# Message passing over 106,250 sorted edges: keys made in two parts, the node product moved into the finishes, superblocks of 46 groups, 45 batches counted and 24 gathered

### Which function is being tuned?

```python
h = jnp.maximum(_layernorm(x, axis=-1), 0.0)          # x: 6250 x 128
agg_src  = segment_sum(h[src], dst, num_segments=6250)  # 106,250 edges, sorted by dst
agg_edge = segment_sum(edge_attr_128, dst, num_segments=6250)
out = x + relu(concatenate([h, agg_src, agg_edge], axis=1) @ W.T + b)
```

### What does the change do?

The windows of the first 128 groups are waited for, made into keys and turned by themselves, and the loop begins with them; GpSimd converts rows and sources between the first pair of window gathers and the other twelve. The keys of the other six pieces are made in ticks 12 to 15 and turned in ticks 17 to 20. The offsets of the rows are made after the keys of the first piece, no longer in the fifth chunk of the layer norm. The second clearing of `agg` goes ahead of the layer norm. The turned h is kept in `hx` (ReLU applied), and its product with W1 becomes a third product of each finish; VectorE adds the bias there. Superblocks have 46 groups, so there are 18 for 824 groups instead of 17 for 816; the last has 42. One batch goes from gathering to counting. W2 is 104 columns. The first item (a batch of edges or gathered rows) comes at tick 14 instead of 3, the first gathered one at 16 instead of 10. Small loads go from ScalarE's queue to SyncE's, and the checks that end in `wrong` come later.

```diff
-    W1, W2 = 32, 128
+    W1, W2 = 32, 104
-    SBG = 48
+    SBG = 46
-    NSB = 17
-    GROUPS = NSB * SBG
+    GROUPS = 824
+    NSB = -(-GROUPS // SBG)
-    COUNT_BATCHES = 44
+    COUNT_BATCHES = 45
...
-        ITEM_AT[10 if g == 0 else 6 + (PAIRS - 10) * g // (GATHERS - 1)] = ("g", COUNT_BATCHES + g)
+        ITEM_AT[16 + (PAIRS - 20) * g // (GATHERS - 1)] = ("g", COUNT_BATCHES + g)
-        t = 3 + n * (PAIRS - 6) // (FULL + 1)
+        t = 14 + n * (PAIRS - 17) // (FULL + 1)
...
             pool.wait_ge(s_start, 1)
             for c in range(GCH):
-                gather(win_d[:, c, :], from_dst, start_i[:, c:c + 1], s_wind)
-                gather(win_s[:, c, :], from_src, start_i[:, c:c + 1], s_wins)
+                rest = int(c > 0)
+                gather(win_d[:, c, :], from_dst, start_i[:, c:c + 1], s_wind[rest])
+                gather(win_s[:, c, :], from_src, start_i[:, c:c + 1], s_wins[rest])
+                if c == 0:
+                    ...
...
             clear(0)
+            clear(1)
             deviation(0)
...
-                nc.scalar.activation(hT[:, k % 2, 0:n], half[k % 2][:, 0:n], ACT.Relu).then_inc(s_hTc, 1)
+                nc.scalar.activation(hx[:, c * CT + t0:c * CT + t1, :],
+                                     hbank[k % 3][:, 0:(t1 - t0) * P].rearrange("p (t f) -> p t f", f=P), ACT.Relu).then_inc(s_hTc, 1)
...
             low_part(CHUNKS - 1)
+            for part in range(4):
+                make_keys(0, 1, part)
+            rel_of_rows()
+            dve.wait_ge(s_keyT, 1)
+            copy_keys(0, 1, made, 0)
+            dve.wait_ge(s_keyc, 2)
+            group_onehots(0)
             take_bases()
-            make_keys()
-            dve.wait_ge(s_keyT, 1)
...
-                if 2 <= t < 2 + 2 * CHUNKS:
-                    node_part(t - 2)
...
+                if 12 <= t <= 15:
+                    make_keys(1, GCH, t - 12)
+                if t == 18:
+                    dve.wait_ge(s_keyT, 2)
+                    copy_keys(1, 5, half[0], 0)
+                    copy_keys(5, GCH, half[1], 0)
...
-                    nc.tensor.matmul(o, agg[:, 1, t * P:(t + 1) * P], wT[:, 1, :], start=True, stop=False)
+                    nc.tensor.matmul(o, hx[:, t, :], wT[:, 0, :], start=True, stop=False)
+                    nc.tensor.matmul(o, agg[:, 1, t * P:(t + 1) * P], wT[:, 1, :], start=False, stop=False)
                     last = nc.tensor.matmul(o, agg[:, 0, t * P:(t + 1) * P], wT[:, 2, :], start=False, stop=True)
...
-                if 1 <= t <= 2 * CHUNKS:
-                    product_h(t - 1)
                 if t < 2 * CHUNKS:
                     turn_h(t)
-                if t == 16:
+                if t == 17:
+                    ...
+                    turn_keys(1, GCH, lambda c: (half[0], (c - 1) * P) if c < 5 else (half[1], (c - 5) * P))
```

More of the change, by code:

```diff
@@ L48, in build @@
     HB = 4
-    SBG = 48
+    SBG = 46
     SBN = SBG * GN
-    NSB = 17
-    GROUPS = NSB * SBG
+    GROUPS = 824
+    NSB = -(-GROUPS // SBG)
+    SB_SIZE = [min(SBG, GROUPS - s * SBG) for s in range(NSB)]
     GCH = -(-GROUPS // P)
@@ L63, in build @@
     XR, GR = 2, 3
-    assert HB == 4 and 2 * KEYW <= 512 and GPAD * GN <= nodes and GATHERS <= P
+    assert HB == 4 and GROUPS % HB == 0 and 2 * KEYW <= 512 and GPAD * GN <= nodes and GATHERS <= P
     FT = edges // P
@@ L106, in build @@
     assert GATH_ORDER == list(range(COUNT_BATCHES, FULL + 1)) and len(EDGE_ORDER) == FULL + 1
-    SUM_AT = {}
+    SUM_AT, SUM_ADD_AT = {}, {}
     for s in range(NSB):
-        ticks = range(SBP * (s + 1) + 2, SBP * (s + 1) + SBP - 1) if s < NSB - 1 else range(PAIRS + 1, PAIRS + 3)
+        first = SBP * (s + 1) + 2
+        ticks = range(first, min(first + SBP - 3, PAIRS)) if s < NSB - 1 else range(PAIRS + 1, PAIRS + 3)
         for n, t in enumerate(ticks):
             SUM_AT[t] = (s, n * SUMS // len(ticks), (n + 1) * SUMS // len(ticks))
-    SUM_ADD_AT = {SBP * (s + 2) + 1 if s < NSB - 1 else PAIRS + 4: s for s in range(NSB)}
+        SUM_ADD_AT[min(SBP * (s + 2) + 1, PAIRS + 1) if s < NSB - 1 else PAIRS + 4] = s
     ITEM_ADD, SUM_ADD, n_add = {}, {}, 0
@@ L134, in needed @@
              if LOW_STEP * i - LOW_BACK < n1 and HIGH_STEP * i + LOW_BACK + W2 > n0]
-        return max(n + [SUM_ADD[s] for s in range(NSB) if s * SBN < n1 and (s + 1) * SBN > n0])
+        return max(n + [SUM_ADD[s] for s in range(NSB) if s * SBN < n1 and min((s + 1) * SBN, GROUPS * GN) > n0])
     FINAL_AT = {}
@@ L236, in build @@
         rows = rows_i.bitcast(F32)
-        hT = temporary(1, 2 * 4 * P).rearrange("p (a n) -> p a n", a=2)
-        seen_ok = temporary(1, GPAD // 2).bitcast(F16)
-        srcs_i = temporary(1, BATCH, I32)
+        win_d = temporary(1, GPAD, I32).rearrange("p (c e) -> p c e", c=GCH)
+        win_s = temporary(1, GPAD, I32).rearrange("p (c e) -> p c e", c=GCH)
+        tile_i = temporary(1, GPAD, I32).rearrange("p (c e) -> p c e", c=GCH)
+        beyond = temporary(1, (GCH - GMASK) * P).rearrange("p (c e) -> p c e", c=GCH - GMASK)
+        key_f = win_d.bitcast(F32)
+        lane_f = win_s.bitcast(F32)
+        srcs_i = temporary(0, BATCH, I32)
         srcs = srcs_i.bitcast(F32)
-        w_sb = temporary(1, 3 * P).rearrange("p (c f) -> p c f", c=3)
-        iota_i = temporary(1, 512, I32)
+        w_sb = temporary(0, 3 * P).rearrange("p (c f) -> p c f", c=3)
+        iota_i = temporary(0, 512, I32)
         near = temporary(0, GPAD, I32).rearrange("p (c e) -> p c e", c=GCH)
         near_lt = temporary(0, GPAD).rearrange("p (c e) -> p c e", c=GCH)
[L245 to L253, removed]
+        mod32_i = temporary(0, P, I32)
+        mod32 = temporary(0, P)
+        spread = temporary(0, P)
+        seen_ok = x_ring[:, 1, :, :].rearrange("p t f -> p (t f)").bitcast(F16)
         early = h16[:, TILES - 26:TILES, :, :].rearrange("p t a f -> p (t a f)")
@@ L525, in _ @@
             for c in range(GCH):
-                gather(win_d[:, c, :], from_dst, start_i[:, c:c + 1], s_wind)
-                gather(win_s[:, c, :], from_src, start_i[:, c:c + 1], s_wins)
+                rest = int(c > 0)
+                gather(win_d[:, c, :], from_dst, start_i[:, c:c + 1], s_wind[rest])
+                gather(win_s[:, c, :], from_src, start_i[:, c:c + 1], s_wins[rest])
+                if c == 0:
+                    pool.wait_ge(s_dst, 16)
+                    pool.tensor_copy(rows[0:FULL, :], rows_i[0:FULL, :]).then_inc(s_rowsf, 1)
+                    pool.wait_ge(s_src, 16)
+                    pool.tensor_copy(srcs[0:GATHERS, :], srcs_i[0:GATHERS, :]).then_inc(s_srcf, 1)
             pool.wait_ge(s_idx, 1)
@@ L616, in _ @@
                 high_part(c)
-                if c == 5:
-                    copy_rel()
             copy_idx()
-            clear(1)
             act.wait_ge(s_lanei, 1)
-            nc.scalar.copy(lane_f, win_s).then_inc(s_lanef, 1)
+            nc.scalar.copy(lane_f[:, 0, :], win_s[:, 0, :]).then_inc(s_lanef, 1)
             act.wait_ge(s_laneT, 1)
-            for a, (c0, c1) in enumerate(((0, 4), (4, GCH))):
-                nc.scalar.copy(lane[:, c0 * P:c1 * P], half[a][:, 0:(c1 - c0) * P]).then_inc(s_keyc, 1)
+            copy_lanes(0, 1, hbank[2], 0)
+            copy_rel()
             def copy_item(n):
@@ L647, in _ @@
                     copy_turned_h(t)
+                if t == 18:
+                    act.wait_ge(s_lanei, 2)
+                    nc.scalar.copy(lane_f[:, 1:GCH, :], win_s[:, 1:GCH, :]).then_inc(s_lanef, 1)
+                if t == 20:
+                    act.wait_ge(s_laneT, 2)
+                    copy_lanes(1, 5, half[0], 0)
+                    copy_lanes(5, GCH, half[1], 2 * P)
                 if t in ITEM_AT:
@@ L747, in find_starts @@
                 nc.vector.tensor_scalar(limit[:, :], start[:, :], -1.0, float(COUNTED), ALU.mult, ALU.add)
[L749 to L760, removed]
@@ new lines, in make_keys @@
+            def make_keys(c0, c1, part):
+                d, s, k, z = win_d[:, c0:c1, :], win_s[:, c0:c1, :], key_f[:, c0:c1, :], tile_i[:, c0:c1, :]
+                rest = int(c0 > 0)
+                if part == 0:
+                    dve.wait_ge(s_wins[rest], 16 * (c1 - c0))
+                    then(nc.vector.tensor_scalar(z, s, 7, None, ALU.arith_shift_right))
+                    nc.vector.tensor_scalar(s, s, P - 1, None, ALU.bitwise_and).then_inc(s_lanei, 1)
+                    if rest:
+                        then(nc.vector.tensor_tensor(beyond, iota[:, 0:P].unsqueeze(1).broadcast_to([P, GCH - GMASK, P]),
+                                                     limit[:, GMASK:GCH].unsqueeze(2).broadcast_to([P, GCH - GMASK, P]), ALU.is_ge))
+                elif part == 1:
+                    dve.wait_ge(s_wind[rest], 16 * (c1 - c0))
+                    then(nc.vector.tensor_tensor(k, d, first_node[:, c0:c1].unsqueeze(2).broadcast_to([P, c1 - c0, P]), ALU.subtract))
+                elif part == 2:
```

(128 more changed lines are left out.)

59 lines of the change are left out of this document (25 added, 34 removed).

### Where does the old version spend its time?

How to read it: one execution, slowest core, us unless ns; L and a number is a source line. 1 busy time by engine, 2 the same in 40 slices (tenths; PEclk the granted TensorE clock), 3 DMA queues, 4 the chain that set the end, 5 groups by cost and what they waited for, 6 DMA issues and landing times.

```text
span 501.9 us, 14020 instructions
## 1 busy us (share of the span) xinstructions
PE 425.3 (85%) x5380; PEld 352.9 (70%) x5380; DVE 365.4 (73%) x949; ACT 306.7 (61%) x594; POOL 360.3 (72%) x340
## 2 busy tenths in 40 slices
PE   0103078889999999999999999999999999999995
PEld 0102056658888887878787878787887878787894
DVE  5895458797878677777777787877777687877722
ACT  6758625476767657565675665566756565665620
POOL 2647677787778777877777777778777777787820
PEclk9999989999999999999999999999999999999999
DMA  8955313356667576667667668776676677657221
GB/s 216 255 167 146 95 55 111 112 166 220 192 182 231 177 219 215 208 200 215 199 202 220 183 177 251 210 215 171 216 237 181 192 222 211 218 174 212 59 60 28
DMA packets 74523, 90.61 MB, mean 181 GB/s; under 512 B 7687, under 2 KB 69192, under 8 KB 74455
## 3 DMA queue, kind: packets, MB, share of 16 engines
q1 hardware_dynamic: 63099, 68.21, 45.4%
q0 software_dynamic: 10720, 21.20, 14.6%
q10 hardware_dynamic: 636, 0.27, 0.3%
HBM read 83.24 MB, written 6.40 MB: 179 GB/s over the span
## 4 chain that ended last, share of the span: by engine, by line
PE 76%; DVE 11%; ACT 4%; issue 3%; POOL 2%; DMA 2%; DVEq 1%; SPq 0%; ACTq 0%
PE bank L1106 33%; PE bank L1137 18%; PE bank L1068 11%; PE bank L1096 5%; PE bank L1123 2%; POOL counts L509 2%; PE bank L1083 2%; PE bank L1124 2%; DVE hot L881 1%; ACT hx L580 1%; DMA gathered<-in_dst 1%; PE bank L1043 1%; DMA counts<-in_src,start_i 1%; ACT counts L644 1%; DVEq L856 1%
## 5 line engine op out<-in xcount | busy, mean ns | idle before, releaser
L509 POOL DMA_INDIRECT gathered<-h_dram,idx x300 | 325.1, 1084 | 94.9 <-issue 94.0
L644 ACT CAST counts<-bank 128x490 f16<-128x490 f32 x408 | 231.6, 573 | 77.2 <-PE bank L1137 68.1
L1106 PE MATMUL bank<-counts,h 128*128 128x240 f16 x1666 | 225.5, 265 | 0.0
L1106 PEld LDWEIGHTS bank<-counts,h 128*128 128x128 f16 x1666 | 161.0, 97 | 14.6
L1137 PE MATMUL bank<-hot 128*128 128x245 f16 x816 | 157.2, 274 | 7.5 <-ACT counts L644 3.4
L881 DVE TENSOR_TENSOR hot<-key,iota_key 128x980 f16<-128x980 f16 x204 | 135.6, 664 | 29.1 <-PE bank L1137 26.5
L1137 PEld LDWEIGHTS bank<-hot 128*128 128x128 f16 x816 | 70.4, 99 | 35.1 <-issue 18.1
L881 DVE TENSOR_TENSOR hot<-lane,iota_lane 128x512 f16<-128x512 f16 x204 | 85.6, 419 | 0.0
L869 DVE TENSOR_TENSOR agg<-agg,bank 128x128 f32 x96 | 27.4, 285 | 59.1 <-PE bank L1096 49.1
L633 ACT COPY part<-bank 128x128 f32<-128x128 f32 x96 | 25.4, 265 | 64.2 <-PE bank L1068 45.7
L1068 PE MATMUL bank<-edge_rows,onehot 128*32 128x128 f32 x1662 | 60.4, 277 | 0.1
(11 more groups left out here) (135 smaller groups left out, 277.1 us busy)
## 6 DMA issues: line engine op xcount, KB each, us to landing
edge_rows<-in_edge_attr SPq DMA_DIRECT2D x69, 768.0 KB
gathered<-h_dram,idx POOLq DMA_INDIRECT x300
x_ring<-in_x SPq DMA_DIRECT2D x11, 256.0 KB
result<-x_ring SPq DMA_DIRECT2D x11, 256.0 KB
hx<-in_x SPq DMA_DIRECT2D x6, 448.0 KB, 6.9
h_dram<-h SPq DMA_DIRECT2D x6, 448.0 KB
counts<-in_dst SPq DMA_DIRECT2D x1, 414.0 KB
gathered<-in_dst SPq DMA_DIRECT2D x1, 384.0 KB
```

The lines of the kernel that those rows point to most:

```text
L509: pool.indirect_dma_start(out=dest, out_offset=None, in_=table, in_offset=bass.IndirectOffsetOnAxis(ap=index, axis=0)).then_inc(done, 16)
L644: nc.scalar.copy(counts[s % 2][:, :, 2 * GN * n:2 * GN * (n + 1)], cnt[t % 2][:, 0:2 * KEYW].rearrange("p (n a) -> p a n", a=TILES)).then_ ...
L1106: last = nc.tensor.matmul(sums[s % 2][:, 0:SBN], h16[:, n // 2, n % 2, :], counts[s % 2][:, n // 2, :], start=(n == 0), stop=(n == SUMS - 1))
```

### How fast was the old version?

| | us |
|---|---|
| median of 3 runs | 504.32 |
| profiled execution: its time, its span | 503.73, 501.9 |
| busy: TensorE, VectorE, ScalarE, GpSimd | 425.3, 365.4, 306.7, 360.3 |
| GpSimd, issue of 300 gathers of h (L509): busy; idle before them, put down to issue | 325.1; 94.0 |
| copy of two groups' counts (ScalarE L644), mean of one; one for each of 408 ticks | 0.573 |
| one-hots of keys and of lanes for four groups (VectorE L881), mean of one, 204 each | 0.664 and 0.419 |
| copy of turned h (ScalarE L594), and bias added (VectorE L733), 512 columns, at 69.86 and 77.06 us | 0.60, 0.69 |
| offsets of the rows: VectorE L691 to L699, PE L1009 to L1011, ScalarE L598 to L600 | 2.5, 2.4, 1.2 |
| the check of spans, its first reduction (VectorE L767) | 1.74 |

### What was predicted before the run?

TensorE bounds the loop, a chain binds ahead of it. Start 9 us earlier, TensorE's loop work net near zero, three to five lost as idle TensorE, about 5 remain: 499.3 us, range 494.5 to 503.8.

### Did it help?

The edit saved 1.6% of the run time.

The changed kernel takes 496.33 us (median of 4 runs, 495.08 to 496.79) against 504.2 us for the kernel before in the same set of runs (503.64 to 505.49). The ratio is 0.9836, with a 95% interval of 0.981 to 0.9863, so about 8 us are gained. The profiled execution has a span of 494.8 us against 501.9.

What follows compares the result with a forecast made beforehand.

Steps and rivals of the forecast that it cites:

- The start: Ahead of the loop: the first piece, gathered long before, starts the loop near 60 us, 9 earlier.
- The products with W1: In TensorE's first ticks: 49 products, 10.8 us, leave there and return in full in the finishes.
- its issue stays just ahead: In the loop: GpSimd's issue, about 16.6 us for a batch, stays just ahead, with one batch less.
- The first 24 ticks: About 20 us of TensorE work against 30, lasting about 29 us; three to five us lost as idle TensorE.
- The placements: TensorE's work in the loop: 24 columns less in 94 placements, 0.04 of 0.41 us each, -3.8 us.
- The sums of superblocks: TensorE's work in the loop: 98 more sums of fewer columns, 3,920 columns more at 102 ns for 240, +1.9 us.
- The way to the other side: Early ticks stretch by 8 us more, or gathered rows come late for tick 16; end near 508 us; slower 0.11.

### Why the prediction had the direction and less than two thirds of the size

The prediction said 499.3 us, 5 us less than before, with a range of 494.5 to 503.8. Measured were 496.33 us, about 8 us less. It had the direction and the order of size. That the number came so near is in part luck: the earlier start was almost 5 us larger than it said, the fall of the clock (2.7 us at least) was not in the sum, and the batch less, on which the whole gain stands, had no price in it.

The main cause of the measured outcome is a pair. TensorE's loop begins 13.7 us earlier, and GpSimd, which issues the gathers, has one batch less to issue, so that it does not hold this lead back. With the first keys made to wait for all seven pieces of windows again, the first count came 7.1 us later and the kernel took 501.75 us, which takes back 5.4 us of the gain. With 25 batches gathered again, and everything else of the change kept, the kernel took 510.6 us: 14.2 us more than the changed kernel and slower than the one before. In that run GpSimd had 39% of the chain of waits, where it has none in the changed kernel. The Trainium skill ("GPSIMD Engine Reference", Key points) says that indirect DMAs can only be used from this engine; here all 300 of them are on it, and 25 batches took 419 us of its time, from 58 to 474 us in a span of 502.

The first 14 ticks of two groups each also take 16.0 us instead of 31.6. That is mostly no gain but work put off: TensorE's busy time in them is 11.9 us instead of 27.0, and the ticks behind them give back 22 us.

The start. The prediction had it that a chain binds ahead of the loop, and that the first piece of keys starts the loop near 60 us, 9 us earlier. The mechanism was right and the size was short: the first count came at 55.2 us. The layer norm, from which the change takes the offsets of the rows, ended at 48.2 us instead of the 52.2 from which the sum started, which is 4.0 us of what the sum missed; from there to the first count it took 7.0 us, and the sum had 7.6. Whether the offsets alone make the 4.0 us was not tried. Three quarters of the start that was taken back reach the end (5.4 us for 7.1).

The products with W1. The prediction had it that they leave the first ticks and return in full in the finishes, net near zero. In TensorE's own time that is what happened: with this move alone on the kernel before, its busy time was 426.1 us against 425.3. The first 14 ticks fell from 31.6 to 17.6 us, and TensorE's work in them from 27.0 to 14.3. And yet that kernel took 510.5 us, 6 us slower than before: it came to its gathered rows too early and waited for GpSimd (4.3 us by the record of DMAs), whose share of the chain rose from 2% to 18%, and the products weighed on the ticks in which TensorE is busy all the time. So this part alone loses. What set the long ticks of the kernel before is open: a ring through four steps (turn, copy, product, addition) over two banks shows in the chain of waits only in the first 9 us, and behind that the chain is on VectorE.

GpSimd. The prediction had it that its issue stays just ahead, with one batch less. This was right, and in the changed kernel TensorE never waits for gathered rows; but it stood as a remark with no price. It is the step that mattered most: 14.2 us by the run with 25 batches. The page of the kernel before showed it: 325 us of issue and 94 us of idle time put down to issue make 419 us between the first gather at 58 us and the end of the counts at 480. An engine in that state is a second bound, even with 2% of the chain.

The first 24 ticks. The prediction had it that they last about 29 us and give back three to five microseconds. They took 32.1 us. The failed step is that the sum priced idle TensorE but not what it does to the clock. TensorE worked 5.9 us of the ten from 60 to 70 us, and from 70 to 90 us its granted clock was at the lower of its two levels, 0.50, for about 17 us. The Trainium skill ("TensorE: Matmul & The Clock Gate", What's actually happening) has it that the throttled state is the default and activity releases it. The traces agree as far as they go: with 72 useless matmuls added in the ticks 6 to 23 the clock stayed at 1.00, and the kernel took 493.6 us, 2.7 less than the changed one. Ticks 14 to 24 still took 14.3 us there against 9.3 before. The rest of that stretch is mostly the keys of the other six pieces, which are made, turned and copied in order behind the one-hots; they are 4.4 us of the chain there.

The placements, the products that move a batch's sums to their nodes. The prediction had 24 columns less in 94 of them, 0.04 of 0.41 us each, -3.8 us. This term was mis-sized. With 128 columns again the kernel took 498.0 us, 1.7 more, and the placements' busy time rose by 2.0 us, 0.02 us each. The 0.41 us came from the end of the loop; near 300 us the chain of the kernel before has 0.23 us for the same pair of matmuls, and 0.21 us in the changed one.

The sums of superblocks. The prediction had 98 more of fewer columns, +1.9 us; its own figures, 3,920 columns at 102 ns for 240, give 1.7. In the chain near 300 us five of these products take 0.49 to 0.50 us instead of 0.51 to 0.52, and the last 49 take 4.42 instead of 5.02. With 98.5 ns and 90 ns for one, the 1764 products make 173 us against 171 for 1666 at 102.4 ns, 2.3 us more.

The way to the other side that the prediction named, early ticks that stretch or gathered rows that come late, did occur in its first half (ticks 14 to 24 lost 6.8 us) and was outweighed. What stays open: the batch less alone, on the kernel before, was not tried, so that it would bring little alone is only argued, from GpSimd's 2% in that kernel's chain. Nor were these tried by themselves: the placing of the offsets, the 46 groups, the first item at tick 14 instead of 3, and the W1 products put back into the first ticks of the changed kernel. Whether the changed kernel needs that last move at all is therefore not shown.

### What carries over to other kernels?

Before you price an earlier start, add up the issue time and the issue gaps of the engine that feeds the loop: if they fill the span from its first to its last transfer, that engine is a second bound, and a start or a shorter prologue pays only together with less work for it. Test the parts of such a change together as well as alone: the moved product lost 6 us alone and stands in a whole that gains 8, and each verdict says little about the other. When a stretch gets shorter, compare TensorE's busy time in it before you credit a wait with it: here 12.7 of 14.0 us were work that came back later. And when you thin out TensorE's work in a stretch, look at the granted clock behind it.

### What did the runs show of the hardware?

- Work that nobody reads made the kernel faster. 72 turns of 128x128 were added in the ticks 6 to 23, where TensorE had been 59% busy from 60 to 70 us; four of them take 0.43 us, so about 0.11 us each. They took 2.7 us off (496.33 to 493.59 us), with the granted clock at 1.00 instead of 0.67 and 0.50 from 70 to 90 us.
- These 72 turns, 7.9 us by that price, raised TensorE's busy time over the whole by only 1.0 us (428.0 to 429.0), since the work around them now ran at the full clock. Busy time over the whole hides what the lower clock costs.
- GpSimd took 1.05 us to issue a gather and 0.30 us until the next, 16.3 us for the twelve of a batch in the changed kernel (16.8 before, from 419 us for 25).
